# A field-interaction kernel: new shifts with two blocks in the fifth operand load, partitions ordered by block, and the outputs of each MLP step in one PSUM bank

## The chip, the cores and the metric

The kernel runs on one core of one Trainium2 chip. The metric is the device time of one execution in microseconds (us), lower is better. Before the change it is 476.08 us, the median of three runs from 475.7 to 476.29 us.

## What is computed

1024 samples have 39 fields each. Every field looks up one row of 32 floats in its own table, which gives `e` of shape (1024, 39, 32). Two interaction layers of a compressed interaction network follow, and then a three-layer perceptron (MLP). Everything is float32.

```python
def _cin_layer(h0, h, W):                      # W: (39 * Fi, K)
    Wr = W.reshape(39, Fi, K)
    return jnp.einsum('bid,bjd,ijk->bkd', h0, h, Wr)
conv1 = _cin_layer(x, x, W1)                   # 39 x 39 products, K = 128
hidden1, final1 = conv1[:, :64, :], conv1[:, 64:, :]
conv2 = _cin_layer(x, hidden1, W2)             # 39 x 64 products, K = 128
z = jnp.sum(jnp.concatenate([final1, conv2], axis=1), axis=2)
h = jnp.concatenate([z, dense_ctx], axis=1)    # (1024, 208)
h = jnp.maximum(h @ W_top1 + b_top1, 0.0)      # 512
h = jnp.maximum(h @ W_top2 + b_top2, 0.0)      # 256
y = h @ W_top3
```

## The kernel before

**Groups.** The batch is cut into 32 groups `k` of 32 samples. A group has 39 x 1024 floats: a row for each field, with 32 samples of 32 floats (4 KB) in it. `NO = 2` groups of operands are held at a time.

**Gather (GpSimd, POOL).** For each group POOL issues ten indirect DMAs (line 161), each of 128 table rows of 128 bytes, into `gath`, which has four buffers. It may run ahead until a buffer is still in use.

**Round trip (SyncE, SP).** SP owns one DMA queue. `write_rows(k)` (lines 143 to 152) waits for the gathers of group `k` and copies `gath` to the DRAM scratch `xs_d` as rows ordered by field: 112 partitions, then 12, then 1. A fourth copy writes the first fields once more behind row 38 (line 152, `AGAIN` = 80 partitions of 1280 bytes), so that a shifted read never has to wrap around. Then five loads (line 183) bring `xs_d` back into `op`: load `n` fills 117 partitions with 39 fields x 3 blocks, where block `b` is the field list shifted by `first + step * b`, as `SHIFTS[n]` says. The function `plane` (line 170) is the source pattern of such a load:

```python
return bass.AP(xs_d.tensor, (k * XROWS + first) * COLS, [[COLS, F], [step * COLS, BLOCKS], [1, COLS]])
```

Its outermost dimension is the 39 fields, and the three blocks come inside it, so partition `3 f + b` holds field `f` of block `b`. The destination is `op[:, k % NO, n, :]`, 117 partitions of 4 KB.

**The order on SP's queue** in group `k`: wait until the rows of `k` are in `xs_d` (`s_x`) and until VectorE has finished group `k - 2` (`s_z`); loads 0, 1, 2 of `k`; wait for the gathers of `k + 1` and write its rows; loads 3 and 4 of `k`. In group 0 all five loads stand ahead of the writes of group 1, and in the last two groups all five follow each other.

**Products (VectorE, DVE).** For the seven pairs in `PRODUCTS` DVE multiplies two operands into `z` (line 210), in two halves of 512 columns. `FRESH` says which load a product waits for first: the first product for loads 0 to 2, the fourth for load 3, the seventh for load 4. Over seven products the shifts meet every pair of fields at least once, and `pair_rows` places the rows of `W1` to match.

**Matmuls (TensorE, PE).** `main` (lines 394 to 402) multiplies the seven `z` tiles with the weights `w1s` into `bank_H`. Of the previous group PE transposes the hidden layer (line 369) and forms the products of fields and hidden units (`gram`, `bank_G`). ScalarE (ACT) empties those banks into `pq` and `gq` (line 249).

**Chunks of four groups.** `behind(k)` runs, for a chunk of 128 samples, `conv2` (20 matmuls), `final1` (26 matmuls), and the MLP: `mlp1` has four outputs of 128 x 128, `mlp2` two and `mlp3` one. These nine outputs take turns in the two banks `bank_C`: output `n` may be written when ACT has emptied output `n - 2`. Each chunk does one of the steps per group. In the last two chunks several follow each other after the last group.

Of the kernel before, what the change touches and what calls it, by code (L numbers as in the profile page):

```python
def build(nc, ctxT, ids, base, table, w1a, w1b, ident, w2, w1fa, w1fb, wt1c, wt1f, bt1, wt2, bt2, wt3, out):
# [10 lines left out]
    P = 128  # L12
    F = FIELDS
    D = table.shape[1]
    NCTX, BATCH = ctxT.shape
    HID = w1a.shape[2]
# [8 lines left out]
    MC2 = M2 // P  # L25
# [13 lines left out]
    NF = len(FILLS)  # L39

    FRESH = [(0, 1, 2), (), (), (3,), (), (), (4,)]
    TURN = max(first + (BLOCKS - 1) * step for first, step in SHIFTS)
    XROWS = F + TURN + 5

    RING = 16
    NCH = NK // CHUNK
# [16 lines left out]
    with ExitStack() as ctx:  # L63
# [73 lines left out]

        block = ctx.enter_context(nc.Block())

        def in_chunk(c):  # L140
            return c * CW % (RING * G), c * CW

# [22 lines left out]
        @block.sync  # L165
        def _(sp):
            sp.dma_start(ids_sb[:, :, :], ids).then_inc(s_ids, 16)
            sp.dma_start(base_sb[:, :], base).then_inc(s_ids, 16)

            def plane(k, first, step):  # L170

                return bass.AP(xs_d.tensor, (k * XROWS + first) * COLS, [[COLS, F], [step * COLS, BLOCKS], [1, COLS]])

            for k in range(NK):
                if k == 0:
                    write_rows(sp, 0)
                sp.wait_ge(s_x[k % NX], written(k))
                if k >= NO:
                    sp.wait_ge(s_z, 2 * NP * (k - NO + 1))
                for n, (first, step) in enumerate(SHIFTS):  # L180
                    if n == 3 and 0 < k < NK - 1:
                        write_rows(sp, k + 1)
                    sp.dma_start(op[:, k % NO, n, :], plane(k, first, step)).then_inc(s_op[k % NO][n], 16)  # L183
                if k == 0:
                    write_rows(sp, 1)

            sp.wait_ge(s_fc, NM * NCH)
            sp.dma_start(out.rearrange("b o -> o b"), y_sb).then_inc(s_out, 16)
            sp.wait_ge(s_out, 16)

        @block.vector
        def _(dve):
            dve.wait_ge(s_ids, 32)
            nc.vector.tensor_tensor(ids_sb[:, :, :], ids_sb[:, :, :], base_sb[:, :].unsqueeze(1).to_broadcast([P, NK, RUN]),
                                    ALU.add).then_inc(s_idx, 1)
            dve.wait_ge(s_w1, 32)
            nc.vector.tensor_tensor(w1s[:, :, :], w1s[:, :, :], w1t[:, :, :], ALU.add).then_inc(s_const, 1)
            nc.vector.memset(xblk[:, :, :, :, :], 0.0).then_inc(s_clear, 1)
            nc.vector.memset(gq[:, :, :], 0.0)
            nc.vector.memset(pq[HID:P, IHI:ILO, :], 0.0).then_inc(s_clear, 1)  # L200

            for k in range(NK):
                for n, (a, b) in enumerate(PRODUCTS):
                    for i in FRESH[n]:
                        dve.wait_ge(s_op[k % NO][i], 16 * (k // NO + 1))
                    if k > 0:
                        dve.wait_ge(s_main, NP * (k - 1) + n + 1)
                    for h in range(2):
                        cols = slice(h * HALF, (h + 1) * HALF)
                        nc.vector.tensor_tensor(z[:, n, cols], op[:, k % NO, a, cols], op[:, k % NO, b, cols],  # L210
                                                ALU.mult).then_inc(s_z, 1)
                if k == 2:
                    dve.wait_ge(s_w1f, 32)
                    nc.vector.tensor_tensor(w1f[:, :, :], w1f[:, :, :], w1g[:, :, :], ALU.add).then_inc(s_const, 1)

            k = NK - 1
            dve.wait_ge(s_main, NP * NK)
            dve.wait_ge(s_ht, k)
            nc.vector.tensor_copy(h_sb[:, :], bank_H[k % 2][:, :]).then_inc(s_h, 1)
            dve.wait_ge(s_ht, NK)  # L220
            dve.wait_ge(s_pg, NF * (k - 1))
            nc.vector.tensor_copy(hx[:, k % 2, :, 0:HID].rearrange("p (g t) c -> p t g c", g=2),
                                  bank_T[:, :].rearrange("p (t g c) -> p t g c", t=TH, g=2)).then_inc(s_hT, 1)
            for j, (t0, t1) in enumerate(FILLS):
                dve.wait_ge(s_pg, NF * k + j + 1)
                src = bank_G[(NF * k + j) % 2][:, 0:(t1 - t0) * G4 * F].rearrange("p (s f) -> p f s", f=F)
                cols = slice((k % RING) * G + t0 * G4, (k % RING) * G + t1 * G4)
                for p0, n, i0 in GPACK:
                    last = nc.vector.tensor_copy(gq[p0:p0 + n, :, cols], src[HID:HID + n, i0:i0 + THIRD])  # L229
                last.then_inc(s_gqc, 1)  # L230

        @block.scalar
        def _(act):
# [66 lines left out]
                    last.then_inc(s_pgc, 1)  # L300

            def finished(c, n):
                act.wait_ge(s_fin, NM * c + n + 1)
                return bank_C[(NM * c + n) % 2]

            def end_conv2(c):
                copy(c2_sb[:, :], finished(c, 0)[0:K2, 0:CW]).then_inc(s_fc, 1)
# [52 lines left out]
        def _(pe):  # L360
# [33 lines left out]
            def main(k, products):  # L394
                for n in products:
                    if n == 0 and k >= 2:
                        pe.wait_ge(s_h, k - 1)
                    pe.wait_ge(s_z, 2 * (NP * k + n + 1))
                    for h in range(2):
                        last = matmul(bank_H[k % 2][64 * h:64 * h + HID, :], w1s[:, n, :], z[:, n, h * HALF:(h + 1) * HALF],  # L400
                                      first=n == 0, last=n == NP - 1)
                    last.then_inc(s_main, 1)

            def copied(c, n):
                if NM * c + n > 0:
                    pe.wait_ge(s_fc, NM * c + n)
                return bank_C[(NM * c + n + 1) % 2]

            def conv2(c):
                at, _ = in_chunk(c)  # L410
                if c == 0:
                    pe.wait_ge(s_w2, 16)
                bank = copied(c, -1)
                pe.wait_ge(s_pgc, NF * CHUNK * (c + 1))
                for f in range(ILO):
                    last = matmul(bank[0:K2, 0:CW], w2f[:, f, :], pq[:, f, at:at + CW], f == 0, f == ILO - 1)
                last.then_inc(s_fin, 1)

            def final1(c):
# [2 lines left out]
                    pe.wait_ge(s_const, 2)  # L422
                if c == NCH - 1:
                    pe.wait_ge(s_gqc, NF)
                bank = copied(c, 0)
                for f in range(THIRD):
                    for h in range(2):
                        last = matmul(bank[64 * h:64 * h + FIN1, 0:CW // 2], w1f[:, f, :],
                                      gq[:, f, at + h * CW // 2:at + (h + 1) * CW // 2], f == 0, f == THIRD - 1)
                last.then_inc(s_fin, 1)  # L430

            def mlp1(c):
                _, col = in_chunk(c)
                if c == 0:
                    pe.wait_ge(s_mlp, 16 * 7)
                for m in range(MC1):
                    cols = slice(m * P, (m + 1) * P)
                    if m == 0:
                        copied(c, 2)
                    bank = copied(c, 1 + m)  # L440
                    matmul(bank[:, 0:CW], wt1c_sb[:, cols], c2_sb[:, :], True, False)
                    matmul(bank[:, 0:CW], wt1f_sb[:, cols], f1_sb[:, col:col + CW], False, True).then_inc(s_fin, 1)

            def mlp2(c):
                for m in range(MC2):
                    bank = copied(c, 1 + MC1 + m)
                    for kc in range(MC1):
                        if m == 0:
                            copied(c, 3 + kc)
                        last = matmul(bank[:, 0:CW], wt2_sb[:, kc, m * P:(m + 1) * P], r1[:, kc, :], kc == 0, kc == MC1 - 1)  # L450
                    last.then_inc(s_fin, 1)

            def mlp3(c):
                bank = copied(c, 1 + MC1 + MC2)
                for kc in range(MC2):
                    copied(c, 3 + MC1 + kc)
                    last = matmul(bank[0:1, 0:CW], wt3_sb[:, kc:kc + 1], r2[:, kc, :], kc == 0, kc == MC2 - 1)
                last.then_inc(s_fin, 1)

            def behind(k):  # L460
# [36 lines left out]

FIELDS = 39
BLOCKS = 3
SHIFTS = [(0, 0), (3, 6), (4, 3), (17, 2), (0, 8)]  # L500
PRODUCTS = [(0, 1), (0, 2), (1, 2), (0, 3), (1, 3), (2, 3), (0, 4)]

CHUNK = 4
# [7 lines left out]
def pair_rows(fields):  # L511

    seen, direct, swapped = set(), [], []
    for a, b in PRODUCTS:
        for f in range(fields):
            for block in range(BLOCKS):
                p, q = ((f + first + step * block) % fields for first, step in (SHIFTS[a], SHIFTS[b]))
                new = (p, q) not in seen
                seen.update([(p, q), (q, p)])
                direct.append(p * fields + q if new else -1)  # L520
                swapped.append(q * fields + p if new and p != q else -1)
    assert len(seen) == fields * fields
# [71 lines left out]
```

## Time and profile before

| | |
|---|---|
| median of three runs | 476.08 us |
| the profiled execution | 475.04 us |
| its span, first to last instruction | 473.2 us |
| outside the span | 1.84 us |
| granted TensorE clock, mean | 0.982 |
| DMA bytes in all | 99.69 MB |
| instructions | 7913 |

The span is the stretch that the profile covers. "Busy" is time in instructions of an engine. The time of DMA is kept for the 16 DMA engines that move the bytes: a DMA share of 1.00 means all 16 at work. "PEclk" is the granted TensorE clock, where 1.00 is 2.4 GHz and 0.50 is 1.2 GHz.

### The profile page before, as it was taken

The numbers are of one execution on the slowest core, as the hardware profiler recorded it, in microseconds if no ns is written. First come the engines' busy times: TensorE is split into PE (matmuls) and PEld (weight loads), VectorE is DVE, ScalarE is ACT, GpSimd is POOL, SyncE is SP. The second block draws the span as 40 slices with busy tenths as digits, with TensorE's granted clock in tenths as the row PEclk, the third lists the DMA queues.
The fourth block names the chain that finished last, engine by engine and source line by source line (L and its number), as shares of the span: only waits on it lengthen the run. The fifth ranks groups of instructions, "written<-read, shape, count | busy, mean of one in ns | idle before, by whom it ended". The sixth has DMA issues, their size and how long they took to land.

```text
span 473.2 us, 7913 instructions
## 1 busy us (share of the span) xinstructions
PE 410.1 (87%) x2688; PEld 229.4 (48%) x2688; DVE 295.1 (62%) x465; ACT 285.7 (60%) x934; POOL 312.3 (66%) x324
## 2 busy tenths in 40 slices
PE   0007598779998999999999999999999999999987
PEld 0002233235554565556555465556555655556576
DVE  3416578658567776765666667777776566668430
ACT  0012077576576747776777647774777677764752
POOL 4777777777777777777777777777777777700000
PEclk9999599898999999999999999999999999999999
DMA  8585687778887888878788888888887888887000
GB/s 226 131 210 160 185 268 242 202 219 253 211 247 230 273 208 217 270 221 232 210 245 230 231 224 253 236 249 220 240 241 209 224 246 240 235 248 239 3 1 0
DMA packets 43934, 99.69 MB, mean 211 GB/s; under 512 B 9803, under 2 KB 21973, under 8 KB 43766
## 3 DMA queue, kind: packets, MB, share of 16 engines
q1 hardware_dynamic: 29090, 85.25, 59.9%
q0 software_dynamic: 10240, 5.26, 8.2%
q10 hardware_dynamic: 4564, 8.68, 6.9%
q8 instruction: 21, 0.34, 0.3%
q14 instruction: 19, 0.16, 0.1%
HBM read 90.76 MB, written 8.39 MB: 210 GB/s over the span
## 4 chain that ended last, share of the span: by engine, by line
POOL 62%; issue 20%; PE 9%; DMA 5%; ACT 2%; DVE 1%; SPq 1%; DVEq 0%
POOL gath L161 62%; PE bank_C L362 4%; PE bank_H L362 3%; DMA op<-xs_d 2%; DMA gath<-in_table,ids_sb 2%; PE bank_G L362 1%; DMA xs_d<-gath 1%; DMA base_sb<-in_base 1%; DVE z L210 1%; ACT pq L249 1%; ACT gq L249 1%; PE bank_T L369 0%; ACT xblk L249 0%; SPq L183 0%; DVE gq L229 0%
## 5 line engine op out<-in xcount | busy, mean ns | idle before, releaser
L161 POOL DMA_INDIRECT gath<-in_table,ids_sb x320 | 312.1, 975 | 102.2 <-issue 97.2
L210 DVE TENSOR_TENSOR z<-op 117x512 f32<-117x512 f32 x448 | 280.7, 697 | 143.7 <-DMA op<-xs_d 136.8
L362 PE MATMUL bank_H<-z,w1s 117*64 117x512 f32 x896 | 223.9, 624 | 52.0 <-DVE z L210 51.2
L362 PEld LDWEIGHTS bank_H<-z,w1s 117*64 117x64 f32 x896 | 56.5, 139 | 146.1 <-issue 97.3
L362 PEld LDWEIGHTS bank_G<-xblk,hx 128*103 128x103 f32 x512 | 67.3, 169 | 50.9 <-issue 26.8
L362 PE MATMUL bank_G<-xblk,hx 128*103 128x156 f32 x512 | 83.6, 307 | 0.4 <-DVE gq L229 0.4
L249 ACT ACTIVATE gq<-bank_G 39x156 f32<-39x156 f32 (+5 forms) x279 | 77.8, 279 | 3.2
L249 ACT ACTIVATE hx<-bank_T 128x512 f32<-128x512 f32 x31 | 18.7, 602 | 94.5 <-PE bank_T L369 94.5
L249 ACT ACTIVATE xblk<-bank_X 32x156 f32<-32x156 f32 x256 | 74.3, 290 | 2.2
L249 ACT ACTIVATE pq<-bank_G 64x240 f32<-64x240 f32 (+1 forms) x192 | 64.5, 336 | 4.3 <-PE bank_G L362 0.8
L362 PE MATMUL bank_C<-pq,w2f 128*128 128x128 f32 x320 | 37.7, 278 | 0.2 <-ACT pq L249 0.2
L362 PEld LDWEIGHTS bank_C<-pq,w2f 128*128 128x128 f32 x320 | 36.4, 192 | 1.9 <-issue 1.9
L249 ACT ACTIVATE hx<-bank_X 128x156 f32<-128x156 f32 x64 | 19.2, 299 | 16.5 <-PE bank_X L377 16.1
L369 PEld LDWEIGHTS bank_T<-ident_f,h_sb 128*128 128x128 f32 x128 | 13.8, 143 | 27.1 <-issue 27.1
L369 PE MATMUL bank_T<-ident_f,h_sb 128*128 128x128 f32 x128 | 21.3, 289 | 0.0
L362 PE MATMUL bank_C<-r,wt_sb 128*128 128x128 f32 (+1 forms) x160 | 20.6, 275 | 0.2
L362 PE MATMUL bank_C<-c_sb,wt1c_sb 128*128 128x128 f32 x64 | 13.3, 289 | 8.4 <-ACT r L319 7.9
L249 ACT ACTIVATE h_sb<-bank_H 128x512 f32<-128x512 f32 x31 | 18.4, 594 | 1.1 <-PE bank_H L362 0.8
L249 ACT ACTIVATE c_sb<-bank_C 128x128 f32<-128x128 f32 x8 | 2.2, 277 | 27.7 <-PE bank_C L362 27.7
L362 PEld LDWEIGHTS bank_C<-r,wt_sb 128*128 128x128 f32 (+1 forms) x160 | 17.0, 170 | 2.4 <-issue 1.3
L249 ACT ACT_TABLE_LOAD x1 | 1.3, 1283 | 23.9 <-DMA xs_d<-gath 23.9
L362 PEld LDWEIGHTS bank_C<-c_sb,wt1c_sb 128*128 128x128 f32 x64 | 9.8, 190 | 10.1 <-ACT r L319 9.4
(22 smaller groups left out, 112.0 us busy)
## 6 DMA issues: line engine op xcount, KB each, us to landing
op<-xs_d SPq DMA_DIRECT2D x160, 468.0 KB
gath<-in_table,ids_sb POOLq DMA_INDIRECT x320
xh<-xs_d ACTq DMA_DIRECT2D x32, 156.0 KB
xs_d<-gath SPq DMA_DIRECT2D x32, 140.0 KB
xs_d<-gath SPq DMA_DIRECT2D x32, 100.0 KB
w2f<-in_w ACTq DMA_DIRECT2D x1, 1280.0 KB, 10.4
wt_sb<-in_wt ACTq DMA_DIRECT2D x1, 512.0 KB, 12.2
xs_d<-gath SPq DMA_DIRECT2D x32, 15.0 KB
```

The costliest lines, as they stand in the source:

```text
L161: pool.indirect_dma_start(out=gath[:, k % NG, j, :], out_offset=None, in_=table, in_offset=bass.IndirectOffsetOnAxis(ap=ids_sb[:, k, j:j + ...
L210: nc.vector.tensor_tensor(z[:, n, cols], op[:, k % NO, a, cols], op[:, k % NO, b, cols], ALU.mult).then_inc(s_z, 1)
L249: return nc.scalar.activation(dst, src, ACT.Copy)
L362: return nc.tensor.matmul(dst, lhsT, rhs, start=first, stop=last)
L369: last = nc.tensor.transpose(bank_T[:, t * P:(t + 1) * P], h_sb[:, t * P:(t + 1) * P], ident_f[:, :])
```

## The change

It has three parts.

1. `SHIFTS` gets new values and a third entry, the number of blocks. Loads 0 to 3 keep three blocks, load 4 has two: 78 partitions, not 117. The seventh product, its `w1s` rows and its two matmuls have 78 rows (`KROWS`). The largest shift goes from 21 to 33, so the second copy of the first rows (`AGAIN`) has 112 partitions, not 80, and `XROWS` 75 rows, not 65.
2. So that two blocks are the first 78 partitions, the order of partitions is now block by block: partition `39 b + f`. In `plane` the outermost dimension is the number of blocks (3, or 2 for load 4), and the 39 fields come inside. `pair_rows` follows.
3. `step_bank` places the outputs of a chunk. Steps (conv2, final1, mlp1, mlp2, mlp3) take turns in the two banks, and the four outputs of `mlp1` lie side by side in one bank, as do the two of `mlp2`. PE no longer waits between them, and ACT waits for the whole step. In the last chunk six of these outputs get banks of their own (`bank_T`, `bank_H`, `bank_G`, `bank_C`).

```diff
-    TURN = max(first + (BLOCKS - 1) * step for first, step in SHIFTS)
-    XROWS = F + TURN + 5
+    TURN = max(first + (blocks - 1) * step for first, step, blocks in SHIFTS)
+    KROWS = [F * min(SHIFTS[a][2], SHIFTS[b][2]) for a, b in PRODUCTS]
+    XROWS = F + TURN + 3
...
+        def step_bank(c, n):
+
+            step = (0, 1, 2, 2, 2, 2, 3, 3, 4)[n]
+            own = {3: bank_T, 4: bank_H[0], 5: bank_H[1], 7: bank_G[0]}
+            if c == NCH - 1 and n in own:
+                return own[n][:, 0:CW]
+            at = (n - {2: 2, 3: 6}.get(step, n)) * CW
+            return bank_C[(5 * c + step) % 2][:, at:at + CW]
...
-            def plane(k, first, step):
+            def plane(k, first, step, blocks):
 
-                return bass.AP(xs_d.tensor, (k * XROWS + first) * COLS, [[COLS, F], [step * COLS, BLOCKS], [1, COLS]])
+                return bass.AP(xs_d.tensor, (k * XROWS + first) * COLS, [[step * COLS, blocks], [COLS, F], [1, COLS]])
...
-                for n, (first, step) in enumerate(SHIFTS):
+                for n, (first, step, blocks) in enumerate(SHIFTS):
                     if n == 3 and 0 < k < NK - 1:
                         write_rows(sp, k + 1)
-                    sp.dma_start(op[:, k % NO, n, :], plane(k, first, step)).then_inc(s_op[k % NO][n], 16)
+                    sp.dma_start(op[0:F * blocks, k % NO, n, :], plane(k, first, step, blocks)).then_inc(s_op[k % NO][n], 16)
...
             def finished(c, n):
-                act.wait_ge(s_fin, NM * c + n + 1)
-                return bank_C[(NM * c + n) % 2]
+                done = n + 1 if c == NCH - 1 else (1, 2, 6, 6, 6, 6, 8, 8, 9)[n]
+                act.wait_ge(s_fin, NM * c + done)
+                return step_bank(c, n)
...
+                copied(c, 2)
                 for m in range(MC1):
                     cols = slice(m * P, (m + 1) * P)
-                    if m == 0:
-                        copied(c, 2)
-                    bank = copied(c, 1 + m)
-                    matmul(bank[:, 0:CW], wt1c_sb[:, cols], c2_sb[:, :], True, False)
-                    matmul(bank[:, 0:CW], wt1f_sb[:, cols], f1_sb[:, col:col + CW], False, True).then_inc(s_fin, 1)
+                    matmul(step_bank(c, 2 + m), wt1c_sb[:, cols], c2_sb[:, :], True, False)
+                    matmul(step_bank(c, 2 + m), wt1f_sb[:, cols], f1_sb[:, col:col + CW], False, True).then_inc(s_fin, 1)
...
-SHIFTS = [(0, 0), (3, 6), (4, 3), (17, 2), (0, 8)]
+SHIFTS = [(0, 0, 3), (1, 9, 3), (3, 15, 3), (16, 6, 3), (0, 7, 2)]
```

What SP issues in one group in the middle of the program, with the semaphores waited for in brackets, is this before the change (`xs_d<-gath` are the writes of the next group's rows, `op<-xs_d` the loads):

```order
L183 DMA op<-xs_d 117x1x1024 [waits s_z,s_x2]
L183 DMA op<-xs_d 117x1x1024 x2
L149 DMA xs_d<-gath 112x320 [waits s_gath3]
L149 DMA xs_d<-gath 12x320
L150 DMA xs_d<-gath 1x256
L152 DMA xs_d<-gath 80x320
L183 DMA op<-xs_d 117x1x1024 x2
```

And of the changed kernel, the same group:

```order
L193 DMA op<-xs_d 117x1x1024 [waits s_z,s_x2]
L193 DMA op<-xs_d 117x1x1024 x2
L159 DMA xs_d<-gath 112x320 [waits s_gath3]
L159 DMA xs_d<-gath 12x320
L160 DMA xs_d<-gath 1x256
L162 DMA xs_d<-gath 112x320
L193 DMA op<-xs_d 117x1x1024
L193 DMA op<-xs_d 78x1x1024
```

The order is the same; the second copy has 112 partitions and the last load 78.

PE's `mlp1` of the first chunk, before (its four outputs in two banks, by turns):

```order
L362 MATMUL bank_C0<-c2_sb,wt1c_sb 128x128 [waits s_fc,s_mlp]
L362 MATMUL bank_C0<-top,wt1f_sb 128x128
L362 MATMUL bank_C1<-c2_sb,wt1c_sb 128x128 [waits s_fc]
L362 MATMUL bank_C1<-top,wt1f_sb 128x128
L362 MATMUL bank_C0<-c2_sb,wt1c_sb 128x128 [waits s_fc]
```

And of the changed kernel:

```order
L373 MATMUL bank_C0<-c2_sb,wt1c_sb 128x128 [waits s_fc,s_mlp]
L373 MATMUL bank_C0<-top,wt1f_sb 128x128
L373 MATMUL bank_C0<-c2_sb,wt1c_sb 128x128
L373 MATMUL bank_C0<-top,wt1f_sb 128x128
L373 MATMUL bank_C0<-c2_sb,wt1c_sb 128x128
```

Nothing is moved here either; the waits on `s_fc` between the outputs are gone.

## Rows read from the trace of the kernel before

**Rows 1.** The page: busy tenths and clock in 40 slices of 11.83 us.
```profile
PE   0007598779998999999999999999999999999987
...
POOL 4777777777777777777777777777777777700000
PEclk9999599898999999999999999999999999999999
DMA  8585687778887888878788888888887888887000
```

**Rows 2.** The page: the chain that ended last, and the two groups with most waiting.
```profile
POOL 62%; issue 20%; PE 9%; DMA 5%; ACT 2%; DVE 1%; SPq 1%; DVEq 0%
...
L161 POOL DMA_INDIRECT gath<-in_table,ids_sb x320 | 312.1, 975 | 102.2 <-issue 97.2
L210 DVE TENSOR_TENSOR z<-op 117x512 f32<-117x512 f32 x448 | 280.7, 697 | 143.7 <-DMA op<-xs_d 136.8
```

**Rows 3.** Busy time by stretch: us, each engine, PEclk, DMA share, GB/s.
```profile
300.00:420.00 120.00, 117.48 (x773) 65.96 (x773) 82.88 (x134) 83.96 (x277) 87.62 (x90) 1.00 0.85 234
...
447.60:473.20 25.60, 21.19 (x197) 17.53 (x196) 4.10 (x11) 11.57 (x37) 0.00 (x0) 1.00 0.00 1
```

**Rows 4.** The same view: weight loads, operand loads in a burst, operand loads alone.
```profile
8.00:12.00 4.00, 0.00 (x0) 0.00 (x0) 2.66 (x2) 0.00 (x0) 3.01 (x4) 1.00 1.03 225
...
78.30:78.70 0.40, 0.33 (x4) 0.13 (x4) 0.40 (x2) 0.19 (x1) 0.40 (x1) 1.00 0.82 338
...
430.00:432.00 2.00, 2.00 (x12) 0.62 (x9) 2.00 (x4) 0.00 (x0) 0.00 (x0) 1.00 0.83 274
```

**Rows 5.** DMA queues (q1 is SP's, q0 POOL's, q10 ACT's): packets, MB, share of 16 engines.
```profile
q1 hardware_dynamic: 29090, 85.25, 59.9%
q0 software_dynamic: 10240, 5.26, 8.2%
```

**Rows 6.** DMA issues: count and KB of each.
```profile
op<-xs_d SPq DMA_DIRECT2D x160, 468.0 KB
gath<-in_table,ids_sb POOLq DMA_INDIRECT x320
xh<-xs_d ACTq DMA_DIRECT2D x32, 156.0 KB
xs_d<-gath SPq DMA_DIRECT2D x32, 140.0 KB
xs_d<-gath SPq DMA_DIRECT2D x32, 100.0 KB
```

**Rows 7.** SP's queue in order of time: start us, us, what; the first loads.
```profile
23.50 4.31 SPq L183 DMA_DIRECT2D op<-xs_d  x5
36.99 0.76 SPq L149 DMA_DIRECT2D xs_d<-gath  x2
```

**Rows 8.** PE in order of time: `mlp1` of chunk 6, the last products of group 31.
```profile
447.58 1.94 PE L362 MATMUL bank_H<-z,w1s 117*64 117x512 f32 x8
...
452.23 0.49 PE L362 MATMUL bank_C<-c_sb,wt1c_sb 128*128 128x128 f32 x2 [1.12 <-ACT r L319]
```

**Rows 9.** Busy time by stretch around the low clock, and PE there.
```profile
48.00:52.00 4.00, 0.00 (x0) 0.00 (x0) 1.23 (x3) 0.00 (x0) 2.85 (x4) 0.50 0.40 108
52.00:56.00 4.00, 3.88 (x10) 1.19 (x12) 2.55 (x5) 0.00 (x0) 3.08 (x4) 0.50 0.71 196
56.00:60.00 4.00, 4.00 (x20) 1.50 (x16) 3.62 (x6) 1.59 (x6) 3.09 (x4) 0.75 0.90 259
...
52.12 5.39 PE L362 MATMUL bank_H<-z,w1s 117*64 117x512 f32 x12 [7.26 <-DVE z L210]
```

**Rows 10.** The chain that ended last, in order of time: the last round trip on it.
```profile
387.91 7.61 DMA gath<-in_table,ids_sb
...
396.63 3.90 DMA xs_d<-gath
...
402.20 9.59 DMA op<-xs_d
```

More of the change, by code:

```diff
@@ L209, in _ @@
                         cols = slice(h * HALF, (h + 1) * HALF)
-                        nc.vector.tensor_tensor(z[:, n, cols], op[:, k % NO, a, cols], op[:, k % NO, b, cols],
+                        nc.vector.tensor_tensor(z[0:KROWS[n], n, cols], op[0:KROWS[n], k % NO, a, cols], op[0:KROWS[n], k % NO, b, cols],
                                                 ALU.mult).then_inc(s_z, 1)
@@ L399, in main @@
                     for h in range(2):
-                        last = matmul(bank_H[k % 2][64 * h:64 * h + HID, :], w1s[:, n, :], z[:, n, h * HALF:(h + 1) * HALF],
+                        last = matmul(bank_H[k % 2][64 * h:64 * h + HID, :], w1s[0:KROWS[n], n, :], z[0:KROWS[n], n, h * HALF:(h + 1) * HALF],
                                       first=n == 0, last=n == NP - 1)
@@ L406, in copied @@
                     pe.wait_ge(s_fc, NM * c + n)
-                return bank_C[(NM * c + n + 1) % 2]
             def conv2(c):
@@ L412, in conv2 @@
                     pe.wait_ge(s_w2, 16)
-                bank = copied(c, -1)
+                copied(c, -1)
                 pe.wait_ge(s_pgc, NF * CHUNK * (c + 1))
                 for f in range(ILO):
-                    last = matmul(bank[0:K2, 0:CW], w2f[:, f, :], pq[:, f, at:at + CW], f == 0, f == ILO - 1)
+                    last = matmul(step_bank(c, 0)[0:K2, :], w2f[:, f, :], pq[:, f, at:at + CW], f == 0, f == ILO - 1)
                 last.then_inc(s_fin, 1)
@@ L424, in final1 @@
                     pe.wait_ge(s_gqc, NF)
-                bank = copied(c, 0)
+                copied(c, 0)
                 for f in range(THIRD):
                     for h in range(2):
-                        last = matmul(bank[64 * h:64 * h + FIN1, 0:CW // 2], w1f[:, f, :],
+                        last = matmul(step_bank(c, 1)[64 * h:64 * h + FIN1, 0:CW // 2], w1f[:, f, :],
                                       gq[:, f, at + h * CW // 2:at + (h + 1) * CW // 2], f == 0, f == THIRD - 1)
@@ L435, in mlp1 @@
                     pe.wait_ge(s_mlp, 16 * 7)
+                copied(c, 2)
                 for m in range(MC1):
                     cols = slice(m * P, (m + 1) * P)
-                    if m == 0:
-                        copied(c, 2)
-                    bank = copied(c, 1 + m)
-                    matmul(bank[:, 0:CW], wt1c_sb[:, cols], c2_sb[:, :], True, False)
-                    matmul(bank[:, 0:CW], wt1f_sb[:, cols], f1_sb[:, col:col + CW], False, True).then_inc(s_fin, 1)
+                    matmul(step_bank(c, 2 + m), wt1c_sb[:, cols], c2_sb[:, :], True, False)
+                    matmul(step_bank(c, 2 + m), wt1f_sb[:, cols], f1_sb[:, col:col + CW], False, True).then_inc(s_fin, 1)
             def mlp2(c):
                 for m in range(MC2):
-                    bank = copied(c, 1 + MC1 + m)
                     for kc in range(MC1):
@@ L449, in mlp2 @@
                             copied(c, 3 + kc)
-                        last = matmul(bank[:, 0:CW], wt2_sb[:, kc, m * P:(m + 1) * P], r1[:, kc, :], kc == 0, kc == MC1 - 1)
+                        last = matmul(step_bank(c, 2 + MC1 + m), wt2_sb[:, kc, m * P:(m + 1) * P], r1[:, kc, :], kc == 0, kc == MC1 - 1)
                     last.then_inc(s_fin, 1)
             def mlp3(c):
-                bank = copied(c, 1 + MC1 + MC2)
                 for kc in range(MC2):
                     copied(c, 3 + MC1 + kc)
-                    last = matmul(bank[0:1, 0:CW], wt3_sb[:, kc:kc + 1], r2[:, kc, :], kc == 0, kc == MC2 - 1)
+                    last = matmul(step_bank(c, NM - 1)[0:1, :], wt3_sb[:, kc:kc + 1], r2[:, kc, :], kc == 0, kc == MC2 - 1)
                 last.then_inc(s_fin, 1)
@@ L514, in pair_rows @@
     for a, b in PRODUCTS:
[L515 to L519, printed above, removed]
+        for block in range(BLOCKS):
+            for f in range(fields):
+                used = block < min(SHIFTS[a][2], SHIFTS[b][2])
+                p, q = ((f + first + step * block) % fields for first, step, _ in (SHIFTS[a], SHIFTS[b]))
+                new = used and (p, q) not in seen
+                if used:
+                    seen.update([(p, q), (q, p)])
                 direct.append(p * fields + q if new else -1)
```

## The prediction

> **What bounds the kernel now.** I read the slices of the page first, then the chain that ended last, then the busy time of stretches. The slices show PE near full from slice 11 on, POOL at a steady 7 until slice 35, and DMA at 7 or 8 nearly everywhere but never at 9 [rows 1]. The chain puts 62% of the span on POOL's gathers and 20% on the issue gaps between them [rows 2]: 320 gathers of 975 ns with 97.2 us of gaps are 409 us, or 12.8 us a group, and POOL is never held up by a buffer. PE needs as much: between 300 and 420 us it is busy 117.48 of 120 us, while the DMA share is 0.85 [rows 3]. So three resources are near their limit together, each at about 12.8 us a group: POOL's issue, PE, and the DMA engines. DVE has slack (143.7 us idle, of which 136.8 us for operand loads [rows 2]), and so has ACT.
>
> **How the loads use the DMA engines.** This decides the case. In the head, where weights of mostly 128 and 112 partitions arrive, the DMA share is 1.03: all 16 engines at work. Where only operand loads are in flight (430 to 432 us, POOL silent) it is 0.83, and in a burst at 78.3 us it is 0.82 [rows 4]. 13/16 is 0.81. An operand load has 117 destination partitions, and its source begins with 39 fields; 13 is the largest number up to 16 that divides both, so each engine gets 9 rows of 4 KB. I read the ceiling of 0.83 as that split: 13 engines full, three with nothing from these loads. The trace alone doesn't say whether the number must divide both outer sizes or the destination's 117 only, since 13 is the answer to either. The changed `plane` tells them apart: its source begins with 3 blocks, or 2. If both count, a load runs on 3 engines, and load 4 on 2 (78 and 2).
>
> The Trainium skill, "DMA: Bandwidth & Descriptors", section "Why a DMA increments its semaphore by 16 and not by 1", says that the generator takes the largest k up to 16 that divides the slowest dimension, if not 1, of both access patterns, and that queues of SP and ACT use the lowest-numbered k engines. By that rule before has k = 13, and the trace agrees (0.83); the change would have k = 3 and 2. It speaks against this change, and its sum is the one below.
>
> **The change, part by part.** (a) *Source order of the loads.* I take three engines, the same three for every load, since 0.83 during several queued loads [rows 4] would be more if each load chose other engines. Then the first engine carries in a group 39 rows from each of loads 0 to 3 (117/3) and 39 from load 4 (78/2): 195 rows of 4 KB, where before it was 5 x 9 = 45.
>
> The price of a row. In the burst the rate was 338 GB/s at share 0.82: 338/(0.82 x 16) = 25.8 GB/s an engine, 4096 B in 159 ns. With loads alone, 274/(0.83 x 16) = 20.6 GB/s: 199 ns [rows 4]. Over the whole kernel SP's queue had 85.25 MB in 59.9% of 16 x 473.2 us, 18.8 GB/s, 218 ns [rows 5]. These are the two ends, 159 and 218 ns. Three engines together would draw some 75 GB/s, far below the 338 GB/s that all of them got in the burst, so there is little to queue for behind the engines and I take 165 ns, near the fast end. 195 x 165 ns = 32.2 us a group.
>
> The same page of the Trainium skill gives about 27 GiB/s an engine in its section "Specifications", 141 ns a row, an estimate; the sum would be 1023 us by it. No stretch of this trace is that fast.
>
> Beside these rows the engine still has its sixteenth of ten gathers, 8.2% of 16 x 473.2 us over 320 x 16 = 0.12 us each [rows 5], 1.2 us; 16 rows of 1280 B of the writes at 25.8 GB/s, 0.8 us; and six half rows of `xh` (2 KB each, 156 KB over 13 engines [rows 6]), 0.5 us. Together 2.5 us, and 34.7 us a group, against the 12.8 us of now. POOL, PE and DVE all fall behind this one: POOL, which is now the chain, will wait for `gath` buffers.
>
> Is the engine busy without a gap? SP queues loads 0 to 2, the writes of the next group, then loads 3 and 4. While the writes are confirmed and SP issues the next load 0, the engine still has 78 rows (13 us) of loads 3 and 4, so I count no gap. `s_z` isn't in the way: DVE needs about 0.7 us for each half product and ends a group some 2 us after its last load. Only group 0 has the writes of group 1 behind all its loads; the engine is empty while they land, 3 us once.
>
> (b) *78 rows, not 117, in load 4.* It removes 3 of 45 rows an engine before, but on two engines it is still 39 rows: no gain under (a). The seventh product and its matmuls have 512 columns as before; fewer partitions cost the same. Nothing.
>
> (c) *AGAIN, 112 not 80 partitions.* Two more rows of 1280 B an engine, 0.1 us a group, counted above.
>
> (d) *MLP outputs in one bank.* It removes PE's wait of 1.12 us in `mlp1` [rows 8], once a chunk. In the loop it is hidden under 34.7 us. In the tail it counts for chunk 6 (1.1 us), and 0.4 us of gaps in the last chunk.
>
> **The tail.** After load 4 of group 31 lands: one z of two halves, 1.4 us, then PE from the middle of the row at 447.58 us, 448.5 to 473.2 us [rows 8]: 24.7, less 1.5 for (d), 23.2 us. The clock may be low then: after the wait of 7.26 us at 44.9 us the granted clock is 0.50 (the 1.2 GHz level) from 48 to 56 us, and 12 matmuls take 5.39 us; it is 0.75 in the next 4 us [rows 9]. Under (a) PE waits as long in every group. Low during some 8 us of the tail's dense work, it adds 8 us. In the loop it costs nothing: PE's 12.8 us a group doubled is 25.6, under 34.7. Tail: 33 us.
>
> **Sum.** First load issued at 23.5 us [rows 7], 2 us until its first rows move, 32 x 34.7 = 1110, 3 for the gap after group 0, 33 tail: 1171.5 us of span, plus 1.84 outside it: **1173 us**. That is against the profiled execution's 475.04 us; the median of the runs is 1.04 us (0.2%) higher, which is no matter here. A difference of 0.2% is about what a measurement of this kernel can tell from none.
>
> With 159 ns: 33.5 a group, 1135. With 159 ns and the 2.5 us of other traffic wholly overlapped: 1055. With 199 ns: 41.3 a group, 1385. With 218 ns: 45.0, 1503.
>
> **The rivals.** *Three engines, but slow rows.* If a row takes 199 ns or more whatever the load (the price is then in the engine's own reading of rows out of DRAM, not in the crowd), the time is 1385 to 1503 us. For it: 199 ns is what loads alone cost. Against it: the burst at 159.
>
> *The split follows the destination* (the other side). If only the 117 and 78 partitions count, all loads stay on 13 engines, and load 4 has 6 rows an engine, not 9: 42 rows for 45. The point that decides is whether the outer 3 of the source enters the split. Then the last round trip on the chain (gathers 7.61, writes 3.90, loads 9.59 us [rows 10]) gets shorter by about 0.6 us (7% of 9.59), POOL still sets the pace to 388 us, and PE's tail gains the 1.5 us of (d): 475.04 - 2.1 = 473 us, 0.4% faster. For it: the trace of before fits it equally well. Against it: a source with only three outermost steps has to be cut inside them to feed 13 engines. The rule cited above speaks against it too.
>
> *Three engines, but other ones for each load.* Then the loads of a group (6.4 us each at 165 ns) run beside each other on different engines, and the total work is what it was. The last lands about 6.4 + 2 us after its issue, not later than the 9.59 us of now [rows 10]. Time 472 to 485 us. Against it: the DMA share at 0.83 with several loads queued.
>
> **How the numbers follow.** Three same engines at 159 to 175 ns a row: 0.76, and its 1173 us is the predicted time. Slow rows: 0.11. Split by the destination: 0.09. Different threes: 0.04. The range runs from 1060 (159 ns with the rest overlapped) to 1400 us (199 ns, rounded up): it leaves out the two cases near 475 us, 0.13, and the slowest of the slow rows. Faster by over 0.2%: 0.08, nearly all of the destination split; within 0.2%: 0.02; slower: 0.90.
>
> **What would show it.** A DMA share near 3/16 = 0.19 through the loop, never near 0.8, with some 75 to 80 GB/s; POOL idle two thirds of the time; DVE waiting for `op<-xs_d` about 25 us in every group; a chain that is DMA `op<-xs_d` from end to end; a group every 34.7 us. A share of 0.8 and a group every 12.8 us would prove the first step wrong. A share of 0.19 with 41 us a group would leave it right and the row's price wrong. A low PEclk in most slices belongs to the forecast, and PE's `mlp1` without the wait of 1.12 us belongs to (d) in every case.

## The result, and the profile after

The changed kernel takes 1114.54 us (median of four runs, 1113.36 to 1116.02) against 475.89 us for the kernel before it beside it. The ratio is 2.343 (95% interval 2.338 to 2.348). The prediction was 1173 us, with a range from 1060 to 1400.

The profiled execution has a span of 1112.6 us. The page of the changed kernel: busy time of the engines, slices of 27.8 us, SP's DMA queue (packets, MB, share of 16 engines), the chain that ended last by engine and by line, and DVE's largest group with its waiting.

```profile
PE 515.7 (46%) x2688; PEld 261.7 (24%) x2688; DVE 296.9 (27%) x465; ACT 285.3 (26%) x934; POOL 312.3 (28%) x324
...
PE   0214443345554535564344644435554344545538
...
POOL 6773333213333222333222333212333222000000
PEclk9966666576767677776668886668676777786769
DMA  6332222222222222222222222222222222221210
...
q1 hardware_dynamic: 27234, 81.45, 19.2%
...
SPq 57%; DMA 39%; PE 2%; issue 1%; POOL 1%; DVE 0%; ACT 0%
DMA xs_d<-gath 36%; SPq L193 34%; SPq L159 21%; DMA op<-xs_d 2%; SPq L160 1%; PE bank_C L373 1%; POOL gath L171 1%; DMA base_sb<-in_base 0%; DMA gath<-in_table,ids_sb 0%; PE bank_G L373 0%; PE bank_H L373 0%; DVE gq L239 0%; DVE z L220 0%; ACT top L259 0%; ACT pq L259 0%
...
L220 DVE TENSOR_TENSOR z<-op 117x512 f32<-117x512 f32 (+1 forms) x448 | 282.5, 694 | 788.1 <-DMA op<-xs_d 788.1
```

DMA stood at 7 and 8 [rows 1] and stands at 2. It moves fewer bytes than before (81.45 MB in SP's queue for 85.25 [rows 5]) and takes 2.3 times as long, while most of the 16 DMA engines have nothing to do. Every compute engine is idle more than half the time. The chain has left POOL and PE and lies on SP's queue (57%) and on the writes of the next group's rows (`xs_d<-gath`, 36%). These writes stand behind the loads on the same engines: one round of them took 3.90 us before [rows 10] and takes 13.23 us now (the chain in order of time):

```profile
501.34 13.23 DMA xs_d<-gath
```

Busy time of the changed kernel by stretch (us, each engine, PEclk, DMA share, GB/s): the middle of the loop, eight microseconds in which no compute engine works, the first seven of them alone, the four after them, and the end.

```profile
400.00:800.00 400.00, 195.00 (x999) 100.09 (x1000) 106.32 (x168) 107.16 (x353) 117.06 (x120) 0.73 0.25 87
537.00:545.00 8.00, 0.00 (x0) 0.00 (x0) 0.00 (x0) 0.00 (x0) 0.00 (x0) 0.50 0.18 74
537.00:544.00 7.00, 0.00 (x0) 0.00 (x0) 0.00 (x0) 0.00 (x0) 0.00 (x0) 0.50 0.19 77
545.00:549.00 4.00, 0.68 (x2) 0.32 (x4) 2.12 (x4) 0.00 (x0) 1.26 (x1) 0.50 0.13 51
1070.00:1077.00 7.00, 0.00 (x0) 0.00 (x0) 1.37 (x3) 0.00 (x0) 0.00 (x0) 0.50 0.14 56
1077.00:1089.00 12.00, 10.77 (x44) 4.25 (x44) 7.08 (x12) 5.76 (x19) 0.00 (x0) 0.81 0.12 47
1089.00:1112.60 23.60, 19.98 (x192) 17.23 (x192) 4.34 (x12) 9.25 (x31) 0.00 (x0) 0.99 0.00 1
```

The third and fourth rows are the ones to read. From 537 to 544 us almost nothing but operand loads moves, and the share is 0.19, where before it was 0.83 [rows 4]; 3/16 is 0.19. Three engines at 77 GB/s are 25.7 GB/s each, or 160 ns for a row of 4 KB. From 545 us the share is 0.13 and the rate 51 GB/s; 2/16 is 0.125, and two engines have 25.5 GB/s each, 161 ns a row. So I read it that the third engine, which has no rows of load 4 (156 in a group, where the first two have 195), runs dry before the others. The second row, 0.18 and 74 GB/s, mixes the two.

The loop of the changed kernel as DVE sees it, in order of time (start us, us, what, and in brackets the wait before it; x6 are three products in two halves each):

```profile
513.98 3.74 DVE L220 TENSOR_TENSOR z<-op 117x512 f32<-117x512 f32 x6 [18.82 <-DMA op<-xs_d]
520.79 3.83 DVE L220 TENSOR_TENSOR z<-op 117x512 f32<-117x512 f32 x6 [3.06 <-DMA op<-xs_d]
527.45 1.29 DVE L220 TENSOR_TENSOR z<-op 78x512 f32<-78x512 f32 x2 [2.83 <-DMA op<-xs_d]
546.88 3.74 DVE L220 TENSOR_TENSOR z<-op 117x512 f32<-117x512 f32 x6 [18.14 <-DMA op<-xs_d]
```

Three products after loads 0 to 2, three after load 3, one after load 4, and the next group 32.9 us later. Load 4 with two thirds of the rows comes 6.66 us after load 3, which came 6.81 us after load 2: both put 39 rows on an engine.

### The profile page after: what moved, and what is told of

It reads as the page before. It is cut to its first block, busy times and chain, and to the rows that moved or that the text cites. A ratio compares the mean times of both kernels' runs of the same rounds, so it can differ in the third digit from the quotient of the medians.

```text
span 1112.6 us, 7890 instructions
## 1 busy us (share of the span) xinstructions
PE 515.7 (46%) x2688; PEld 261.7 (24%) x2688; DVE 296.9 (27%) x465; ACT 285.3 (26%) x934; POOL 312.3 (28%) x324
## 3 DMA queue, kind: packets, MB, share of 16 engines
q1 hardware_dynamic: 27234, 81.45, 19.2%
## 4 chain that ended last, share of the span: by engine, by line
SPq 57%; DMA 39%; PE 2%; issue 1%; POOL 1%; DVE 0%; ACT 0%
DMA xs_d<-gath 36%; SPq L193 34%; SPq L159 21%; DMA op<-xs_d 2%; SPq L160 1%; PE bank_C L373 1%; POOL gath L171 1%; DMA base_sb<-in_base 0%; DMA gath<-in_table,ids_sb 0%; PE bank_G L373 0%; PE bank_H L373 0%; DVE gq L239 0%; DVE z L220 0%; ACT top L259 0%; ACT pq L259 0%
## 5 line engine op out<-in xcount | busy, mean ns | idle before, releaser
L373 PE MATMUL bank_H<-z,w1s 117*64 117x512 f32 (+1 forms) x896 | 303.2, 794 | 593.6 <-DVE z L220 592.2
L220 DVE TENSOR_TENSOR z<-op 117x512 f32<-117x512 f32 (+1 forms) x448 | 282.5, 694 | 788.1 <-DMA op<-xs_d 788.1
L373 PEld LDWEIGHTS bank_H<-z,w1s 117*64 117x64 f32 (+1 forms) x896 | 66.8, 168 | 745.5 <-issue 525.9
L373 PE MATMUL bank_G<-xblk,hx 128*103 128x156 f32 x512 | 88.5, 318 | 0.4 <-DVE gq L239 0.4
L373 PEld LDWEIGHTS bank_G<-xblk,hx 128*103 128x103 f32 x512 | 70.6, 175 | 54.7 <-issue 51.7
L373 PE MATMUL bank_C<-pq,w2f 128*128 128x128 f32 x320 | 42.9, 300 | 0.3 <-ACT pq L259 0.3
L373 PEld LDWEIGHTS bank_C<-pq,w2f 128*128 128x128 f32 x320 | 41.6, 214 | 2.5 <-issue 2.5
L373 PE MATMUL bank_C<-gq,w1f 112*64 112x64 f32 x416 | 17.1, 253 | 0.0
L373 PEld LDWEIGHTS bank_C<-gq,w1f 112*64 112x64 f32 x416 | 15.9, 165 | 1.8 <-issue 1.6
L373 PE MATMUL bank_C<-top,wt1f_sb 80*128 80x128 f32 x58 | 14.2, 335 | 0.0
```

The costliest lines, as they stand in the source:

```text
L220: nc.vector.tensor_tensor(z[0:KROWS[n], n, cols], op[0:KROWS[n], k % NO, a, cols], op[0:KROWS[n], k % NO, b, cols], ALU.mult).then_inc(s_z, 1)
L373: return nc.tensor.matmul(dst, lhsT, rhs, start=first, stop=last)
```

## The experiments

**The outermost dimension alone, in the kernel before.**

```diff
-                return bass.AP(xs_d.tensor, (k * XROWS + first) * COLS, [[COLS, F], [step * COLS, BLOCKS], [1, COLS]])
+                return bass.AP(xs_d.tensor, (k * XROWS + first) * COLS, [[step * COLS, BLOCKS], [COLS, F], [1, COLS]])
...
-        for f in range(fields):
-            for block in range(BLOCKS):
+        for block in range(BLOCKS):
+            for f in range(fields):
```

> The kernel before with one thing changed: the source of the five loads begins with the 3 blocks, and the weight rows follow that order. Shifts, five loads of 117 partitions and the MLP's banks stay. Theory (3 engines because the source begins with 3): the first engines carry 5 x 39 = 195 rows in a group, as in the changed kernel, so the time is that of the changed kernel, 1105 to 1125 us, with a DMA share of 0.25 in the loop. Rival (the new shifts, the larger second copy or the load of 78 partitions cost the time): 474 to 480 us.

Measured: 1112.55 us, against 474.63 for the kernel before on the same chip, with a share of 0.25 in the loop (200 to 400 us). Like the other runs up to load 4 on ScalarE's queue, and those with added traffic, this kernel was measured once. Two lists in another order make the whole loss of this size; the shifts, the 78 rows, the larger copy and the MLP banks have no part in it.

**Loads 0 to 3 on 13 engines, load 4 on two.** "Block by block" means one DMA for each block, so that both sides are 39 rows:

```diff
-                    sp.dma_start(op[0:F * blocks, k % NO, n, :], plane(k, first, step, blocks)).then_inc(s_op[k % NO][n], 16)
+                    if n in (0, 1, 2, 3):
+                        for g in range(blocks):
+                            sp.dma_start(op[F * g:F * g + F, k % NO, n, :], plane(k, first + step * g, 0, 1)).then_inc(s_op[k % NO][n], 16)
+                    else:
+                        sp.dma_start(op[0:F * blocks, k % NO, n, :], plane(k, first, step, blocks)).then_inc(s_op[k % NO][n], 16)
...
```

> The changed kernel with loads 0 to 3 issued block by block (39 rows at 39 partitions, 13 engines), and load 4 as it is (source begins with 2). Theory (rows on the fullest engine set the period): the first two engines carry 4 x 9 + 39 = 75 rows; at 165 ns a row and 0.8 us of other traffic 13.2 us a group, at 200 ns and 2.5 us 17.5 us, so 485 to 620 us, most likely about 540. Rival (each load uses engines of its own choice): about 475 us. Rival (the number of issues or the shape in itself is slow): over 620 us.

Measured: 630.38 us, above the 485 to 620 that I gave and inside the second rival's range (issues or their shape slow in themselves). That rival is out all the same: the kernel with every load by block, below, has more such issues and takes 477.21 us. One load of five on two engines costs 156 us. The profile of this kernel: a crowded and a quiet stretch, DVE's and SP's queue in order of time, then what SP waited for (us in total, times, longest).

```profile
302.00:306.00 4.00, 4.00 (x27) 2.53 (x26) 0.00 (x0) 3.45 (x12) 3.09 (x4) 1.00 0.85 240
308.00:312.00 4.00, 3.25 (x60) 2.12 (x56) 0.10 (x1) 3.02 (x12) 0.00 (x0) 1.00 0.17 58
...
306.45 1.29 DVE L224 TENSOR_TENSOR z<-op 78x512 f32<-78x512 f32 x2 [4.97 <-DMA op<-xs_d]
311.90 7.48 DVE L224 TENSOR_TENSOR z<-op 117x512 f32<-117x512 f32 x12 [4.16 <-DMA op<-xs_d]
325.00 1.29 DVE L224 TENSOR_TENSOR z<-op 78x512 f32<-78x512 f32 x2 [5.61 <-DMA op<-xs_d]
...
301.29 0.62 SPq L197 DMA_DIRECT2D op<-xs_d  x1
312.50 3.63 SPq L195 DMA_DIRECT2D op<-xs_d  x9
...
SPq L189 <- DVE z L224: 172.5, 29, 7.9
```

In the crowded stretch a row is dearer: 240/(0.85 x 16) = 17.6 GB/s an engine, 232 ns. From 308 to 312 us the share is 0.17: most engines have run dry while the two fullest still work. DVE's rows tell which loads moved when. Load 4 of one group has landed at 306.45 us, loads 0 to 2 of the next at 311.90 (27 rows on each of the two engines, in the quiet), and loads 3 and 4 by 325.00 (9 + 39 rows, in the crowd). 27 rows at 160 ns (4.3 us), 48 at 232 ns (11.1) and the 2.5 us of other traffic are 17.9 us. The loop took (628.6 - 23.9 - 24.7)/32 = 18.1, if head and tail are those of the changed kernel. So the sum over the fullest engine fits, with two prices that I read after the run. SP's wait for `z` follows from load 4's lateness: product seven of a group ends late and frees the operands late. It left the two engines no gap here: load 4 was issued by 302 us and landed at 325.00, and the next loads stood in the queue from 312.50 us on.

**Load 4 on 13 engines, the others on three.** The same edit with `n in (4,)`.

> The changed kernel with load 4 alone issued block by block on 13 engines, loads 0 to 3 as they are (source begins with 3). Theory (rows on the fullest engine): 4 x 39 + 6 = 162 rows, 162/195 of the loop: 27.5 us a group in place of 32.9, about 940 us. Rival (each DMA has a fixed price, or SP's issue is what is slow): no shorter than the changed kernel, 1110 us or more, since there is one issue more.

Measured: 976.94 us, where I expected about 940. There is one issue more in a group and the time is 138 us less: the rows count, not the issues. By the same head and tail it is 29.0 us a group, 1.5 more than expected; what makes it so I did not look for.

**Load 4 from ScalarE's queue.**

```diff
-                    sp.dma_start(op[0:F * blocks, k % NO, n, :], plane(k, first, step, blocks)).then_inc(s_op[k % NO][n], 16)
+                    if n < 4:
+                        sp.dma_start(op[0:F * blocks, k % NO, n, :], plane(k, first, step, blocks)).then_inc(s_op[k % NO][n], 16)
...
+                if k >= NO:
+                    act.wait_ge(s_z, 2 * NP * (k - NO + 1))
+                first, step, blocks = SHIFTS[4]
+                act.dma_start(op[0:F * blocks, k % NO, 4, :], plane(k, first, step, blocks)).then_inc(s_op[k % NO][4], 16)
```

> The changed kernel with load 4 issued from ScalarE's queue, so that SP issues four loads in a group and not five. Theory (the engines' rows set the period, SP only waits for room): the first two engines still carry 195 rows, so 1090 to 1130 us. Rival (SP's blocked issue is the limit, 57% of the chain is SP's queue): one load in five leaves SP, so about 4/5 of the loop, 900 to 940 us.

Measured: 1120.42 us. SP issues one load in five less and nothing is won. So both queues feed the same few engines, and SP's 57% of the chain is not work of its own that could be taken off it.

**All loads block by block, and its three companions.** These four ran with five rounds on one chip, the kernel before at 476.76 us there.

> The changed kernel with every load issued block by block, so that source and destination both begin with 39 and 13 engines run; new shifts, 78 rows in the fifth operand and the MLP in one bank are kept. Theory (the engines were the whole loss): back near the kernel before, 465 to 485 us, since 14 blocks x 3 = 42 rows an engine stand against 45, POOL's 12.8 us a group stays, and the MLP's waits are worth 1 to 2 us. In the run with load 4 on two engines a row cost about 250 ns while 13 engines ran; if that is a price of loads by block, 42 x 0.25 + 2.5 = 13 us a group and the time is 475 to 490 us. Rival (shifts or the 112-partition copy cost something themselves): above 490 us.

> The kernel before with the third part of the change alone: MLP outputs of a step side by side in one bank. Theory: PE's wait of 1.1 us in mlp1 of chunk 6 and 0.4 us of gaps at the end are on the path after the last gather, so 1 to 2 us faster, ratio 0.996 to 0.998. Rival (one bank written by PE and read by ACT by turns costs what it saves, or the wait was covered): ratio 0.999 to 1.002.

> As the kernel with every load by block, but with the MLP's outputs in turns as before. Theory: 1 to 2 us above it. Rival (the MLP's banks do nothing): the same within 0.5 us.

> As the kernel with every load by block, but load 4 has its third block back (its pairs are met already, so their weight rows are zero): 45 rows an engine and 15 load issues for 42 and 14. Theory if the loads' rows are on the path: 3 x 0.2 = 0.6 us a group, up to 19 us in all. Theory if POOL's issue (12.8 us a group) is the limit, as predicted for 13 engines: no more than 1 us slower.

| kernel | us | ratio to before (95%) |
|---|---|---|
| changed, all loads block by block | 477.21 | 1.001 (0.998 to 1.004) |
| before, with the MLP's banks alone | 474.06 | 0.994 (0.991 to 0.997) |
| block by block, MLP as before | 477.15 | 1.000 (0.997 to 1.003) |
| block by block, load 4 with three blocks | 475.87 | 0.998 (0.994 to 1.001) |

With 13 engines back the loss is gone. What the change was about, fewer rows in load 4, is worth nothing that can be measured here: with the third block back the ratio is 0.998 against 1.001, and the intervals overlap. SP's queue and the chain say why, of all loads by block first and of the kernel with three blocks in load 4 second:

```profile
q1 hardware_dynamic: 32610, 81.47, 64.2%
...
POOL 60%; issue 19%; PE 14%; DMA 5%; SPq 1%; DVE 1%; ACT 0%; DVEq 0%
```

```profile
q1 hardware_dynamic: 34274, 86.58, 66.7%
...
POOL 64%; issue 20%; PE 10%; DMA 4%; DVE 1%; SPq 1%; ACT 0%; POOLq 0%
```

In both the chain lies on POOL's gathers and the issue between them, as before the change [rows 2], and the third block only raises the queue's share, from 64.2% to 66.7%. The rows of load 4 are not on the path. A second observation: the first kernel's queue moves 81.47 MB in 64.2% of 475.3 us, 16.7 GB/s an engine (17.2 in the second), where before had 18.8 with the fields outermost [rows 5]. So loads by block are somewhat slower on each engine. Why they are I did not isolate (three times as many DMAs, or another order of addresses).

The MLP's banks are worth 0.6% where the loads are left as they are (2.7 us, with an interval from 1.2 to 4.2). In that kernel PE never waits between the outputs of `mlp1`; its `mlp1` of chunk 5, PE in order of time:

```profile
396.74 0.39 PE L372 MATMUL bank_C<-c_sb,wt1c_sb 128*128 128x128 f32 x2
...
397.19 0.39 PE L372 MATMUL bank_C<-c_sb,wt1c_sb 128*128 128x128 f32 x2
...
397.63 0.39 PE L372 MATMUL bank_C<-c_sb,wt1c_sb 128*128 128x128 f32 x2
...
398.08 0.39 PE L372 MATMUL bank_C<-c_sb,wt1c_sb 128*128 128x128 f32 x2
```

How many of these waits were on the path can't be read off so small a gain. In the kernel before the chain reaches PE only at 415.78 us, so the wait of chunk 6 and the 0.4 us at the end count: 1.5 us. With the new banks it lies on PE from 309.40 us on. The first two rows are PE before, with the waits of chunks 4 and 5; the third is the chain after the edit:

```profile
349.78 0.49 PE L362 MATMUL bank_C<-c_sb,wt1c_sb 128*128 128x128 f32 x2 [1.12 <-ACT r L319]
400.61 0.49 PE L362 MATMUL bank_C<-c_sb,wt1c_sb 128*128 128x128 f32 x2 [1.12 <-ACT r L319]
...
309.40 1.08 PE bank_H L372 x4
```

By that chain the waits of chunks 4, 5 and 6 and the 0.4 us count, 3.8 us. The interval holds both. In the loads by block the same edit shows nothing (477.21 and 477.15); the intervals of some 1.4 us on either side don't exclude 1 to 2 us.

**What other traffic costs on the full engines.** The measured group of 32.9 us is shorter than the 34.7 us of the sum. I suspected the other traffic on the same engines and issued more of each kind in turn, into places that nothing reads.

```diff
+                for j in range(2):
+                    act.dma_start(more[:, k % NO, j, :], xs_d[k, 0:F, :].rearrange("f (h c) -> f h c", h=2)).then_inc(s_xh[k % NO], 16)
...
```

> The changed kernel with two more copies of the xh load in every group, on ScalarE's queue, into buffers that nothing reads: 12 more half rows of 2 KB an engine, 1.0 us of an engine's time in a group at 83 ns each. Theory (traffic of another queue runs beside the loads' rows on the same engine): the time rises by less than 10 us, which would explain why the measured group is 32.9 us and not 34.7. Rival (an engine's traffic adds up, as the prediction had it): +32 us, about 1145.

```diff
+            for j in range(4):
+                engine.dma_start(more[k, j, :, :], rows[0:AGAIN, :]).then_inc(s_x[k % NX], 16)
...
```

> The changed kernel with four more copies of the second write (112 partitions, 1280 bytes each) in every group, on SP's own queue, into scratch that nothing reads: 28 more rows an engine, 1.4 us at 50 ns each. Theory (one queue's rows go one after the other): +45 us, about 1158. Rival (they too are hidden, in gaps or beside the rows): less than 15 us.

```diff
+                    pool.indirect_dma_start(
+                        out=more[:, k % NG, j, :], out_offset=None, in_=table,
+                        in_offset=bass.IndirectOffsetOnAxis(ap=ids_sb[:, k, j:j + 1], axis=0)).then_inc(s_gath[k % NG], 16)
...
```

> The changed kernel with every gather issued twice, the second into a buffer that nothing reads: 20 gathers in a group, 25.6 us of POOL's issue, still under the 32.9 us of a group. The first group is ready some 12.8 us later in either case. Theory (gathers are nearly free beside the loads' rows, so the surplus of 1.7 us a group in the predicted sum was theirs): about 1114 + 13 = 1127 us, at most 1135. Rival (they cost their 1.2 us a group like the rest): 1127 + 38 = 1165 us or more.

Spans against the changed kernel's 1112.6 us: 1165.1 with more on ScalarE's queue, 1.6 us a group where I had counted 1.0; 1163.4 with more on SP's, 1.6 for 1.4; 1142.2 with the gathers doubled, of which 10.5 us are the later first load (34.41 us, not 23.89), so 0.6 us a group for 1.2. The theory that another queue's traffic is hidden fell: it adds up, and more than its own bytes. The gathers lie between theory (at most 1135 us) and rival (1165 or more): they cost half of what I had counted.

## Why the prediction was right, and where its sizes were off

**What bounds the kernel now** held: with the engines back at 13, three kernels with loads by block end within 0.3% of before, and only a saving on PE moved the time.

**Engines from the outermost sizes.** Held. The share fell from 0.83 [rows 4] to 0.19 with loads alone, and the order of two loops alone gives 1112.55 us. The trace of before could not choose between "divides both" and "follows the destination"; after it the question is closed for these shapes: 117 destination partitions with an outer 39 gave 13 engines, with an outer 3 gave 3, and 78 with an outer 2 gave 2 (share 0.13). The rule of the Trainium skill, "DMA: Bandwidth & Descriptors", section "Why a DMA increments its semaphore by 16 and not by 1", says the same, and the trace agrees (0.19 and 0.13). The rival of the destination split is out. So is that of other engines for each load: loads 2, 3 and 4 landed 6.8 and 6.7 us after each other, and load 4 on a queue of its own, which could then have run beside the others, saved nothing (1120.42 us).

**165 ns a row.** A little too much: 160 ns measured, near the 159 ns of the burst. The slow-rows rival is out. The Trainium skill's 27 GiB/s an engine ("DMA: Bandwidth & Descriptors", section "Specifications"), 141 ns as an estimate, was not reached.

**34.7 us a group.** This term was too large: 32.9 between the two groups shown. Over all groups, from the first load at 23.89 us to the landing of the last at 1087.95 us, it is 33.25 a group; the sum had (2 + 1110 + 3)/32 = 34.8 for that. 195 rows of 160 ns are 31.2. The other traffic I price by the added copies: six half rows are half of the 1.6 us for twelve, 0.8; the 16 rows of writes are 16/28 of 1.6, 0.9; the gathers are 0.6. Together 2.3 us for my 2.5, so 33.5 us a group against 33.25: the parts add up within 0.3 us. Most of what was too large is the row's price, 195 x 5 ns = 1.0 us. This term made 51 of the 59 us by which the forecast span was too long, and the tail the other 8.

**No gap between groups.** Held: load 4 landed at 527.45 us and loads 0 to 2 of the next group at 546.88, 19.4 us for 117 rows, or 166 ns a row with the traffic between them.

**The fifth load's 78 rows: nothing.** Held, under few engines (39 rows either way, 1112.55 us with three blocks and 1114.54 with two) as well as on 13.

**The MLP's banks: 1.5 us in the tail, hidden in the loop.** Under the slow loads it can't be seen. Alone it gave 2.7 us, and the 1.5 us lie inside the interval of 1.2 to 4.2. Whether waits of earlier chunks counted too stays open.

**Tail of 33 us.** The term that was furthest off for its size: 24.65 us from the landing of the last load, where the last product starts, to the end (1087.95 to 1112.6). The last stretches above show why. The clock is 0.50 while PE waits, 0.81 in the twelve busy microseconds before the last product, and 0.99 after. With loads 0 to 3 of the last group PE already had work (10.77 of those 12 us), so I charged the low clock to the wrong side of the last load.

**What to see in the profile.** POOL idle two thirds (busy 28%), DVE's wait (788.1 us in all, 24.6 a group) and a low clock came as named. The chain did not: I named `op<-xs_d` from end to end; it is 57% SP's queue and 36% the writes that stand behind the loads, with 2% for `op<-xs_d` itself. The share of 0.19 holds for loads alone; with the rest it is 0.25.

## What to carry to other kernels

Before reordering a DMA's dimensions for the sake of a layout, look at the outermost size on both sides: in these loads, what divides both set how many engines work. Here 13 became 3, the rows on the fullest engine went from 45 to 195, and the time grew 2.3 times, less than the rows, because other engines had set the pace before. The DMA share of a stretch with one kind of transfer tells the number of engines (0.83 for 13 of 16, 0.19 for 3), and the fullest engine's rows times the price of a row give the time. And ask what a smaller transfer is worth before paying for it: here it was nothing, and the small third part of the change, alone, was the one that helped.

## What was not expected of the hardware

SP's issues of loads got slow when engines were few. Five in a row took 4.31 us before [rows 7], under 0.9 us each. In the changed kernel, SP's queue in order of time, and the last three of those first five issues one by one, as the chain has them:

```profile
501.91 24.99 SPq L193 DMA_DIRECT2D op<-xs_d  x5
526.95 7.53 SPq L159 DMA_DIRECT2D xs_d<-gath  x2
...
514.59 0.69 SPq L193
515.33 4.46 SPq L193
519.83 7.08 SPq L193
```

An issue can take up to 7 us, and whatever stands behind it on SP waits too. I take it that it waits until the engines have room; that moving a load off SP saved nothing fits this. A busy queue engine in a chain can thus be a sign of full DMA engines. And the price of a row varies: 160 ns with two or three engines at work, 232 ns in a crowded stretch at share 0.85. The number of engines alone does not set it, as the burst before had 159 ns at share 0.82 [rows 4]; what does stays open.
